# The first expert tile's transposes placed behind the last group's attention output on TensorE

### Which function is being tuned?

```python
xn = layernorm(x)
x = x + L0_attn(xn) + L0_ffn(xn)      # 16 heads, linear attention: q, k = elu(.) + 1; out = q (k^T v) Wo + bo
xn = layernorm(x)
x = x + L1_attn(xn) + L1_ffn(xn)      # 8 heads, causal without softmax, gated by silu(u), RMS norm

# L0_ffn: top 2 of 8 experts by softmax(xf @ gate_w.T), hidden 176, and a shared expert of 2 * 176
hg, hu = einsum('th,ehi->eti', xf, wg), einsum('th,ehi->eti', xf, wu)
eo = einsum('eti,eih->eth', silu(hg) * hu, wd)
y  = einsum('te,eth->th', wdense, eo) + silu(xf @ swg) * (xf @ swu) @ swd
# L1_ffn: top 2 of 8 experts, hidden 512, gelu(x w1 + b1) w2 + b2
```

### Which lines change?

In step NG + LEAD, TensorE's instructions are put in another order: the wait for `sh_ready` and the transposes of the first tile (into bank 3) come behind `output0(e)` of the last group (into bank 7), at the end of the step. No instruction is added or removed, and the lists of the other engines are as before.

```diff
@@ tensor_program, for step in range(LEAD, STEPS0)
                 if old:
                     mixing0(e)
-                if step == NG + LEAD:
-
-                    pe.wait_ge(sh_ready, 3 * NG)
-                    rows_to_columns(0, 0, 3)
                 if step in RANKS[0]:
...
                     columns0(step, 1)
                 if old:
                     output0(e)
+                if step == NG + LEAD:
+
+                    pe.wait_ge(sh_ready, 3 * NG)
+                    rows_to_columns(0, 0, 3)
```

### What did one profiled run look like?

How to read it: one execution, slowest core, us unless ns; L and a number is a source line. 1 busy time by engine, 2 the same in 40 slices (tenths; PEclk the granted TensorE clock), 3 DMA queues, 4 the chain that set the end, 5 groups by cost and what they waited for, 6 DMA issues and landing times.

```text
span 926.1 us, 22378 instructions
## 1 busy us (share of the span) xinstructions
PE 843.4 (91%) x7975; PEld 750.0 (81%) x7975; DVE 699.8 (76%) x1809; ACT 575.0 (62%) x1185; POOL 627.6 (68%) x607
## 2 busy tenths in 40 slices
PE   3789999999699999997998898897999899999997
PEld 2678878889699989985675666665899799999996
DVE  7787787886376998895799998898564465667786
ACT  5756565444277667767887776673564466666662
POOL 4157676777204888786788888887777777766663
PEclk9999999999899999998999999999899899999999
DMA  9799992116539998962111111115676687799996
GB/s 263 234 407 398 395 393 82 50 49 200 207 121 278 308 314 253 272 212 73 34 43 36 39 42 41 42 44 174 221 242 222 219 281 245 267 308 335 362 359 188
DMA packets 130990, 191.06 MB, mean 206 GB/s; under 512 B 15808, under 2 KB 85952, under 8 KB 130752
## 3 DMA queue, kind: packets, MB, share of 16 engines
q1 hardware_dynamic: 96720, 141.21, 45.5%
q0 software_dynamic: 16640, 34.37, 11.2%
q10 hardware_dynamic: 17520, 14.06, 4.8%
HBM read 110.74 MB, written 80.97 MB: 207 GB/s over the span
## 4 chain that ended last, share of the span: by engine, by line
PE 57%; DVE 23%; issue 6%; ACT 5%; DMA 4%; SPq 3%; POOL 2%; DVEq 0%; ACTq 0%; POOLq 0%
PE pair L887 12%; PE pair L834 5%; PE pair L833 5%; PE pair L835 5%; PE pair L864 3%; PE pair L754 3%; PE pair L667 3%; DVE a_en L1574 2%; DVE X L1507 2%; ACT a_rows L1674 2%; PE pair L1008 2%; PE pair L674 2%; PE pair L1031 2%; DVE stats_t L1142 2%; PE pair L676 2%
## 5 line engine op out<-in xcount | busy, mean ns | idle before, releaser
L1997 POOL DMA_INDIRECT sent<-a_rows,slot x224 | 221.6, 989 | 79.3 <-issue 56.2
L2008 POOL DMA_INDIRECT ex_joined<-outs,slot x128 | 134.9, 1054 | 85.7 <-DMA outs<-ex_tile_out 51.1
L2099 POOL DMA_INDIRECT back<-ex_tile_out,address x136 | 149.6, 1100 | 60.7 <-issue 31.7
L833 PE MATMUL pair<-ex_x_hi,ex_w_hi 128*128 128x256 f32 x497 | 147.7, 297 | 0.0
L834 PE MATMUL pair<-ex_x_lo,ex_w_hi 128*128 128x256 f32 x497 | 141.6, 285 | 0.0
L835 PE MATMUL pair<-ex_x_hi,ex_w_lo 128*128 128x256 f32 x497 | 141.4, 285 | 0.0
L887 PE MATMUL pair<-ex_stage,ex_hid 128*128 128x128 f32 x1136 | 132.5, 275 | 0.0
L887 PEld LDWEIGHTS pair<-ex_stage,ex_hid 128*128 128x128 f32 x1136 | 129.9, 192 | 0.0
L1709 ACT ACTIVATE ex_w_hi<-ex_stage 128x768 fp32r<-128x768 f32 (+1 forms) x72 | 67.5, 938 | 89.1 <-DMA ex_stage<-in_experts 89.1
L1835 ACT ACTIVATE ex_hid<-pair,ex_stage 128x256 f32<-128x256 f32 x284 | 107.2, 496 | 1.1 <-PE pair L835 1.0
L1345 DVE TENSOR_TENSOR ex_w_lo<-ex_stage,ex_w_hi 128x768 fp32r<-128x768 f32 (+1 forms) x72 | 77.4, 1075 | 30.8 <-ACT ex_w_hi L1709 30.2
(11 more groups left out here) (247 smaller groups left out, 1993.6 us busy)
## 6 DMA issues: line engine op xcount, KB each, us to landing
ex_stage<-in_experts SPq DMA_DIRECT2D x72, 578.0 KB, 5.2
outs<-v_heads SPq DMA_DIRECT2D x8, 4352.0 KB, 32.8
ex_stage<-in_experts SPq DMA_DIRECT2D x72, 320.0 KB
ex_tile_in<-sent SPq DMA_DIRECT2D x72, 128.0 KB
outs<-ex_tile_out SPq DMA_DIRECT2D x71, 128.0 KB
ex_joined<-back ACTq DMA_DIRECT2D x15, 512.0 KB, 7.8
ex_tile_in<-sent SPq DMA_DIRECT2D x54, 132.0 KB
X<-in_x SPq DMA_DIRECT2D x16, 256.0 KB, 5.1
```

What stands on the lines that cost most here:

```text
L833: pe.matmul(o[:, of_half], wh, x_hi[i % 2][:, of_half], start=True, stop=False)
L1997: pool.indirect_dma_start(out=sent[layer], out_offset=bass.IndirectOffsetOnAxis(ap=slot_i[layer][k][:, s, j:j + 1], axis=0), in_=rows[laye ...
L2008: pool.indirect_dma_start(out=joined[g % NJOIN][:, j, k, :], out_offset=None, in_=outs, in_offset=bass.IndirectOffsetOnAxis(ap=slot_i[0][k ...
L2099: pool.indirect_dma_start(out=back, out_offset=bass.IndirectOffsetOnAxis(ap=address[i % NSIDE][:, s // HALF, s % HALF:s % HALF + 1], axis= ...
```

### What were the times without the change?

| | before |
|---|---|
| time, median of 3 runs | 928.37 us (925.79 to 929.21) |
| profiled execution, its own time | 927.59 us |
| its span in the profile | 926.1 us |
| mean granted TensorE clock | 0.977 of full |
| TensorE busy (matmul) | 843.4 us, 91% |
| VectorE busy | 699.8 us, 76% |
| GpSimd busy | 627.6 us, 68% |
| ScalarE busy | 575.0 us, 62% |

### Did it help?

The kernel needs nearly the same time, 0.37% less.

The change makes the kernel 0.37% faster: 925.8 us against 929.69, medians of 20 runs each, with a ratio of 0.9963 (95% interval 0.9945 to 0.998). The ratio and its interval come from the fast runs alone and are not the quotient of the two medians, which lie 3.9 us apart. Taken of the median before, the ratio is 3.4 us, 1.9 to 5.1 by the interval. Single runs of one kernel lie up to 14 us apart (918.97 to 933.3 after), so that differences of this size are only read from medians and, better, from the traces.

The account below looks back on a forecast made before the run. The prediction took TensorE's wait for the first expert tile, and the output work behind it, to bound the seam. 928.4 less 3.5 us gave 924.9; it predicted 924.8 us, 921.8 to 928.0 in 8 cases of 10.

Parts of the forecast that it names:

- None of the output work needs the tile, and it fits into the wait: TensorE's wait for the first expert tile: last group's bias, attention and shared products fit there, about 4.0 us from 239.9.
- VectorE's chain follows at once, 3.6 us earlier: VectorE behind the first tile's low part: adding the last group's output starts at 248.44 instead of 252.07, second tile likewise earlier.
- First expert products near 248.6 instead of 252.2; the seam gives 3.5 us: TensorE at the seam: first expert products start 3.6 us earlier, with the low part; gain 2 to 4 us, likeliest 3.5.
- The missed term is the clock: TensorE around the first transposes: if its clock falls, 18 first products take up to 4.3 us, losing 1 to 2 us.
- the 3.6 and 0.3: At the seam with the clock up: first expert products 3.6 us earlier, and 0.3 us gained by the transposes.
- The gain should reach the end: Behind the seam TensorE runs from tile to tile without idling, so the 3.5 us reach the end: 924.9 us.
- the forecast's way to a time that isn't faster: Behind the seam: the experts' later gathers or another transfer set the pace and take the whole gain back, leaving 928.4 us.

### Why was the prediction right, and which term of it was off?

**The main cause.** At the seam between the attention pipeline and the experts, the first expert tile lands some 3.5 us after its load is issued, whatever TensorE does. Before, TensorE stood idle for 6.47 us until then and did 5.1 us of attention and shared output behind it, in front of the second tile's transposes and the first expert products. The change puts that work into the idle time. From the first tile's issue to the third tile's transposes, behind which both kernels take 4.38 us per tile, it was 12.99 us before and 10.69 after, 2.30 us less. That this is the order's doing is shown from three sides: with TensorE kept busy through its wait, so that the clock stayed full in both orders, it was 11.47 us in the old order and 8.91 in the new one; with 8.0 us of other work put behind the first transposes it was 14.44 us, the kernel taking 1.0024 of before; with only the attention products ahead of the transposes and the shared ones left behind it was 12.42. These distances come from one trace each. VectorE's earlier addition of this output has a part in the gain: with it early and TensorE late all the same, the step from the second to the third tile's transposes took 2.58 us instead of 3.62.

**None of the output work needs the tile, and it fits into the wait.** Right: its products ran from 240.12 to 243.95, where 239.9 to 243.9 was forecast, at full clock, and the transposes began 3.58 us behind the issue instead of 3.50.

**VectorE's chain follows at once, 3.6 us earlier.** Right: its addition of the output to X went from 252.07 to 248.69 and the second tile's low part (what is left of the tile once ScalarE has rounded it to its high part; TensorE waits for it) was ready at 252.05 instead of 255.44, 3.4 us earlier. The step from there to the kernel was not right: with TensorE's clock at half, VectorE no longer ended last, and 1.4 us of this lay unused.

**First expert products near 248.6 instead of 252.2; the seam gives 3.5 us.** This is the step that failed, by its size. The products began at 249.77, 2.46 us earlier instead of 3.6, and the seam gave 2.3. The missed term is the clock. The prediction named its fall and priced it at 1 to 2 us, but left it out of the likeliest case. It fell at about 246.2, 2.25 us after TensorE's last work, just as the tile landed, and the first transposes, those of the second tile and 15 of the 18 first expert products ran at 1.2 GHz. With TensorE kept busy in the 2.4 us that were left of its wait, by 2.2 us of idle products, the clock stayed at 2.4 GHz, the distance was 8.91 us, and the kernel took 0.9949 of before (0.993 to 0.9967). So the fall costs 1.78 us by these traces, and without it the seam gives 4.08, a little more than the 3.6 and 0.3 that the forecast had for a clock that stays up. A smaller miss: the forecast let the first products start with the first tile's low part, but the second tile's transposes stand ahead of them, 0.74 us at half clock and 0.39 at full (249.04 to 249.43 with the wait filled). At full clock that costs the seam nothing, as VectorE's split ends last there.

The Trainium skill, TensorE: Matmul & The Clock Gate, section "HAM oscillation — how this bites in real kernels", describes this pattern, a matmul kernel that waits for a DMA and then starts cold, at half clock, each time. The traces agree: the granted clock was 0.50 behind the waits of 6.5, 4.8 and 2.4 us here. Behind waits of 1.6 us and less it stayed at 1.00 where it had not fallen before.

**Could the clock alone have done it?** No: with the old order and the 6.4 us of wait filled with idle products the clock stayed full, and the distance was 11.47 us, 1.52 less than before, where the change gave 2.30 with the clock down. The order on top of the full clock is worth 2.56 more. This rests on the traces: the time of that run, 0.9994 of before (0.9972 to 1.0016), doesn't tell it from either.

**The gain should reach the end: 924.8 us.** Right within what can be told. In the two traces the last down products of the first layer's experts lie 1.9 us apart, the first of the second layer's 3.1 and the last ones 2.6, and the spans 2.7. So the seam's 2.1 to 2.3 us arrive. What is above them is not tied to the order: between the first two of these points it took 246.6 us before and 245.4 with the change, but also 245.2 in the old order with the wait filled and 246.5 with only the attention products moved. The granted clock varies there too (from 420 to 460 us 0.87 before, 0.91 with the change, 0.79 to 0.96 in the six other runs), but the old order with the wait filled had the lowest, 0.79, and the shortest stretch, 245.2 us. What makes the stretch vary stays open. The measured 3.4 us (1.9 to 5.1) hold both the seam's 2.3 and the forecast 3.5, so the time alone doesn't decide between them. That 3.4 came so near to 3.5 is partly luck, as the seam itself gave 1.2 us less than forecast; and the forecast 924.8 was counted down from a median of 3 runs, 928.37, where the 20 runs gave 929.69. A later stage that takes the gain back, the forecast's way to a time that isn't faster, did not show.

All kernels in one table, seam against time:

| kernel | first issue to third tile's transposes | against before | time against before (95%) |
|---|---|---|---|
| before | 12.99 us | | |
| the change | 10.69 | -2.30 | -3.4 us (-5.1 to -1.9) |
| the change, wait filled (2.2 us) | 8.91 | -4.08 | -4.7 (-6.5 to -3.1) |
| the change, wait filled too long (4.2 us) | 10.28 | -2.71 | -3.6 (-6.1 to -1.0) |
| old order, wait filled (6.4 us) | 11.47 | -1.52 | -0.6 (-2.6 to +1.5) |
| only the attention products moved ahead | 12.42 | -0.57 | -0.7 (-2.2 to +0.8) |
| the change, 8.0 us of work behind the first transposes | 14.44 | +1.45 | +2.2 (+0.3 to +4.1) |
| old order, wait filled far too long (12.7 us) | 17.86 | +4.87 | +3.1 (+1.1 to +5.1) |

The distances are from one trace each. The times are the ratios less 1, times 929.4 us. Each interval holds the trace's own number, which fits that what the seam gains or loses reaches the end about whole; the intervals are 3 to 5 us wide, and two of them hold 0, so they don't show it closer than that.

### What carries over to other kernels?

Where an in-order engine waits for a DMA at a seam between stages, put work that doesn't need the data ahead of the wait, and price it by how much earlier the next stage can start, not by the idle time that it fills. Here 4.1 us less idle time ahead of the landing gave 2.3 us: behind the landing a wait of 1.6 us for the tile's low part came in the place of the work, and the clock took its share. On TensorE then ask what idle time is left over, because the clock can fall in it and run the next stage's first products at half speed. Idle products in the rest of the wait paid at the seam when they ended before the landing (8.91 us against 10.69; in the time, 923.7 against 925.8 us, the intervals overlap) and lost 1.4 us of this again when they ran 1.4 us past it.

### What did the runs show of the hardware?

- The granted clock fell after rather different idle times of TensorE: about 3.0 us in the kernel before (from 239.52 to 242.56), 2.25 with the change, 2.1 with only the attention products moved ahead. In the runs where it was full it stayed so through idle times of 1.6 us. It came back about 3.4 us after TensorE's restart before, 4.1 with only the attention products moved, and with the change only at 253, 6.8 us after its fall, 1.61 us of them spent waiting again. The moments of the fall and the return follow from its readings per window (0.78 in 242 to 243 means that it was full for 0.56 us). Section "What's actually happening" of the Trainium skill's TensorE: Matmul & The Clock Gate has two levels, 1.2 and 2.4 GHz, and a moment of change that isn't tied to the kernel's own start. The readings of 0.50 and 1.00 agree with the levels; the idle times of 2.1 to 3.0 us fit the second point but don't test it.
- A float32 product of 128x128 shows as two passes, 0.11 us each at full clock, 0.21 at half: 28 products took 6.42 us, 9 took 2.17. A product of fp32r operands with 256 columns took 0.12 us and one pass.
